# Attention layers laid anew: score products on row halves, and one softmax unit of four moved to ScalarE

## The chip, the core and the metric

The kernel runs on one core of one Trainium2 chip. The metric is the device time of one execution in microseconds; shown are the median and the spread of three runs. The trace is one further execution, recorded by the hardware profiler. Its span runs from the first to the last instruction.

## The reference, cut to what matters

The input `x` has 8 sequences of 512 tokens with 128 channels, in fp32. It is normalised, and two things are added to it: one layer of global attention, and six layers of local attention with a feed-forward part. The change touches only the second part:

```
for i in range(6):
    x = attn_layer(shift_tokens(x), Wqkv[i], q_scale[i], k_scale[i], Wo[i]) + x
    x = ffn_layer(shift_tokens(x), ln_g[i], ln_b[i], W1[i], b1[i], W2[i], b2[i]) + x

attn_layer: q, k, v = split(x @ Wqkv)            # 16 heads of 64
            q, k = l2norm(q) * qs, l2norm(k) * ksc; rotary with a scale
            sim = (q . k) * 8, masked             # windows of 32 queries, each sees 64 keys
            out = softmax(sim) @ v;  return out @ Wo
ffn_layer:  xn = (x - mean) / sqrt(var + 1e-5) * g + b   # over the 128 channels
            a, gate = split(xn @ W1 + b1);  return a * gelu(gate) @ W2 + b2
```

## The kernel before, in words

The program first runs the global attention (`global_attention_part`), then the layers (`layers_part`). An *item* is one sequence in one layer, so there are 48 items (6 layers times 8 sequences). A sequence of 512 tokens is four tiles `t` of 128 tokens, or 16 windows of 32. The 16 heads go in four *units* `g` of four heads each.

Work is laid in a software pipeline that is written out by hand. Each engine has a function `body(i, ...)`, called for one i after another. In it x_1, x_2 and so on are the items i-1, i-2 and so on, so one body does the projections of one item, the scores and softmax of the item before, the attention sum of the one before that, and so on. Nothing is scheduled at run time: each engine does its list in order and waits on semaphores, which are given by counts (`Tally`).

What one item costs, by engine:

- TensorE: 16 projections `project` (L980, 128x512, fp32, which the chip runs as two passes); sums of squares by head `square_sums` (L990); transposes that spread the key norms, `spread_norms` (L1018); scores (L1029); transposes of the tokens (L1038); `attend` (L1049), which multiplies the tokens by the probabilities; `combine` (L1061), 16 products with the folded value and output weights; `centred` (L1068) and `variance` (L1004) for the layer norm; `up` (L1078) and `down` (L1085).
- ScalarE: squares of the projections (L1308), widened norms (L1321), exponentials (L1325), copies out of PSUM (L1331, L1339), squares of the centred tokens (L1352), Gelu (L1359).
- VectorE: `products` of projections and rotary tables (L1165), an inverse square root in ten steps on the square sums (`norms`, L1178 and the helper at L58 to L65), masks, maxima, sums, 32x32 transposes of the probabilities (L1219), and the residual sums.
- GpSimd: rotations (L1411, L1412), sums of squares (L1417), and three passes over each unit's scores: less the maximum (L1421), times the query norm (L1428), times the inverse sum (L1433).
- SyncE: issues the DMAs which move queries and keys to the partitions where the scores need them (L896, L906), and the next layer's weights.

A score product before: the keys of two heads lie in a block-diagonal array `kbd`, half of it zeros, so that one product contracts over 128 rows and streams 128 columns (two heads of 64 keys). The 32 queries of a window are the stationary operand, so an instruction uses a 128x32 part of the array, and four windows (c = 0 to 3) can run beside each other.

PSUM: projections alternate between two banks `pj_ps`. All other products but `combine` and `down` take slots of a ring of two, `pair_ps`; a slot is handed on when the engine that reads it is done.

## Time and profile before

| what | value |
|---|---|
| median of three runs | 3470.89 us (3467.76 to 3474.08) |
| profiled execution, span | 3463.4 us |
| profiled execution's own time | not recorded apart; the fastest of the three runs is 4.4 us above its span, the median 7.5 us |
| granted TensorE clock, mean | 0.982 |
| PE busy | 3295.0 us, 95% |
| DVE busy | 2841.0 us, 82% |
| POOL busy | 2637.8 us, 76% |
| ACT busy | 1825.1 us, 53% |

Busy times are by engine, and they overlap. The span of a matmul in the trace includes its way through the array, so consecutive matmuls overlap, and a PE that is busy is not PE at its peak. In the chain of waits (the work that ended last, followed back from the end) each piece is the time between two starts or ends on the chain, so the pieces add up without overlap.

### The profile page before, as it was taken

What the parts mean: (1) busy time and instruction counts of PE and PEld (TensorE: products, weight loads), DVE (VectorE), ACT (ScalarE), POOL (GpSimd) and SP (SyncE); (2) the same over time, 40 slices, a digit from 0 to 9 for tenths busy, and PEclk for the clock granted to TensorE, in tenths of its full rate; (3) what the DMA queues carried; (4) which work ended last, traced back from release to release, by engine and by line L of the source; (5) the groups of instructions that cost most, each with busy time, mean ns of one, the idle gap of its engine ahead of it and who ended that gap; (6) DMA issues with size and microseconds to landing.
All of it is one profiled execution on the core that took longest, in us unless ns stands there. A gap on an engine that the chain in (4) does not pass through costs nothing.

```text
span 3463.4 us, 71935 instructions
## 1 busy us (share of the span) xinstructions
PE 3295.0 (95%) x27964; PEld 1634.9 (47%) x27964; DVE 2841.0 (82%) x3289; ACT 1825.1 (53%) x2684; POOL 2637.8 (76%) x1918
## 2 busy tenths in 40 slices
PE   6899976899999999999999999999999999999987
PEld 4333333454545454555545454555555454555443
DVE  6899937888888888888888888888888888888863
ACT  2578843455454555555454555555454555555442
POOL 3223228988888888888888888888888888888860
PEclk7899988999999999999999999999999999999999
DMA  6333133333333333333323333323333233333331
GB/s 211 81 61 64 37 103 78 74 74 74 81 73 83 77 72 72 85 81 75 80 68 77 76 85 78 72 70 86 81 73 79 71 77 76 86 75 74 74 75 30
DMA packets 178111, 270.05 MB, mean 78 GB/s; under 512 B 42480, under 2 KB 67056, under 8 KB 176112
## 3 DMA queue, kind: packets, MB, share of 16 engines
q1 hardware_dynamic: 174032, 251.03, 30.0%
q10 hardware_dynamic: 3744, 14.43, 1.2%
q8 instruction: 225, 3.69, 0.5%
q14 instruction: 110, 0.90, 0.1%
HBM read 44.43 MB, written 19.55 MB: 18 GB/s over the span
## 4 chain that ended last, share of the span: by engine, by line
PE 65%; DVE 5%; POOL 5%; SPq 4%; ACT 4%; issue 1%; DMA 1%; POOLq 0%; DVEq 0%; ACTq 0%
PE ly_to_ps L1061 19%; PE ly_pj_ps L980 14%; PE ly_pair_ps L1029 8%; PE ly_pair_ps L1049 7%; SPq L906 4%; PE ly_pair_ps L1078 4%; PE ly_to_ps L1085 4%; DVE ly_prod L1165 3%; ACT ly_u L1339 3%; PE ly_pair_ps L1018 2%; PE ly_nq_ps L990 2%; DMA ly_kbd<-ly_kr 1%; PE ly_pair_ps L1038 1%; POOL ly_kr L1412 1%; POOL ly_kr L1411 1%
## 5 line engine op out<-in xcount | busy, mean ns | idle before, releaser
L1165 DVE SCALAR_TENSOR_TENSOR ly_prod<-ly_pj_ps,ly_few,ly_tables 128x1024 f32<-128x1024 f32 x768 | 964.6, 1272 | 189.7 <-ACT ly_sq L1308 171.6
L1308 ACT ACTIVATE ly_sq<-ly_pj_ps 128x512 f32<-128x512 f32 x768 | 451.1, 602 | 745.6 <-PE ly_pj_ps L980 701.9
L980 PE MATMUL ly_pj_ps<-ly_xs,ly_wqk 128*128 128x512 f32 x1536 | 795.1, 615 | 34.2 <-DVE ly_prod L1165 21.8
L1061 PE MATMUL ly_to_ps<-ly_u,ly_mvo 128*128 128x512 f32 x1536 | 720.6, 598 | 0.2 <-DVE x_all L1238 0.2
L1417 POOL TENSOR_TENSOR ly_sq<-ly_sq 128x512 f32<-128x512 f32 x384 | 490.7, 1278 | 229.1 <-ACT ly_sq L1308 228.7
L1339 ACT COPY ly_u<-ly_pair_ps 128x1024 f32<-128x1024 f32 x384 | 378.7, 1013 | 239.0 <-PE ly_pair_ps L1049 239.0
L1421 POOL TENSOR_TENSOR ly_sx<-ly_sx,ly_smax 128x1024 f32<-128x1024 f32 x192 | 365.4, 1903 | 145.1 <-DVE ly_smax L1205 145.1
L980 PEld LDWEIGHTS ly_pj_ps<-ly_xs,ly_wqk 128*128 128x128 f32 x1536 | 268.8, 191 | 426.2 <-issue 291.5
L1061 PEld LDWEIGHTS ly_to_ps<-ly_u,ly_mvo 128*128 128x128 f32 x1536 | 277.1, 190 | 287.2 <-issue 287.2
L1049 PE MATMUL ly_pair_ps<-ly_pt,ly_xt 32*128 32x512 f32 x3072 | 383.9, 613 | 20.0 <-ACT ly_u L1339 13.0
L1029 PE MATMUL ly_pair_ps<-ly_kbd,ly_qp 128*32 128x128 f32 x12288 | 376.0, 276 | 24.2 <-DMA ly_kbd<-ly_kr 21.0
L1029 PEld LDWEIGHTS ly_pair_ps<-ly_kbd,ly_qp 128*32 128x32 f32 x12288 | 330.8, 111 | 142.8 <-issue 98.9
L1433 POOL TENSOR_TENSOR ly_sx<-ly_sx,ly_rsum 128x1024 f32<-128x1024 f32 x192 | 365.3, 1903 | 24.3 <-DVE ly_rsum L1213 24.3
L1428 POOL TENSOR_TENSOR ly_sx<-ly_sx,ly_rn 128x1024 f32<-128x1024 f32 x192 | 365.4, 1903 | 7.0
L497 DVE TENSOR_REDUCE ga_mx<-ga_f_ps 128x2 f32<-128x1024 f32 x256 | 299.5, 1220 | 32.0 <-PE ga_f_ps L331 31.6
L648 ACT ACTIVATE ga_pt<-ga_s_ps 128x512 f32<-128x512 f32 x512 | 277.7, 597 | 73.7 <-PE ga_s_ps L354 59.9
L1078 PE MATMUL ly_pair_ps<-ly_xn,ly_w1c 128*128 128x512 f32 x576 | 275.8, 601 | 4.7 <-ACT ly_u L1339 4.6
L1325 ACT ACTIVATE ly_sx<-ly_sx 128x1024 f32<-128x1024 f32 x192 | 203.3, 1059 | 120.7 <-POOL ly_sx L1428 120.2
L1191 DVE TENSOR_TENSOR ly_kr<-ly_kr,ly_pair_ps 128x1024 f32<-128x1024 f32 x192 | 232.9, 1213 | 32.5 <-PE ly_pair_ps L1018 32.4
L1198 DVE TENSOR_TENSOR ly_sx<-ly_pair_ps,ly_mask 128x1024 f32<-128x1024 f32 x192 | 232.9, 1213 | 24.7 <-PE ly_pair_ps L1029 14.9
L1049 PEld LDWEIGHTS ly_pair_ps<-ly_pt,ly_xt 32*128 32x128 f32 x3072 | 143.8, 184 | 224.7 <-issue 166.8
L1411 POOL TENSOR_TENSOR ly_kr<-ly_prod 128x512 f32<-128x512 f32 x192 | 244.6, 1274 | 4.2 <-DMA ly_kbd<-ly_kr 3.8
(122 smaller groups left out, 4351.8 us busy)
## 6 DMA issues: line engine op xcount, KB each, us to landing
ly_qp<-ly_qr SPq DMA_DIRECT2D x768, 128.0 KB, 2.3
ly_kbd<-ly_kr SPq DMA_DIRECT2D x1536, 64.0 KB, 2.0
ga_parts_dram<-ga_parts SPq DMA_DIRECT2D x16, 384.0 KB, 2.5
ga_qs<-ga_parts_dram SPq DMA_DIRECT2D x96, 64.0 KB
ga_ks<-ga_parts_dram SPq DMA_DIRECT2D x96, 64.0 KB
ly_wqk<-in_wqk SPq DMA_DIRECT2D x24, 256.0 KB, 3.4
ly_mvo<-mvo_dram SPq DMA_DIRECT2D x6, 1024.0 KB, 6.5
mvo_dram<-ga_pt ACTq DMA_DIRECT2D x4, 1024.0 KB, 6.1
```

Of the source, the lines that this page charges most:

```text
L980: pe.matmul(pj_ps[:, j % 2, :], wqk[:, g, j % TILES, :], xs[:, n % 2, WIN:], start=True, stop=True).then_inc(proj_ready.sem, 1)
L1029: last = pe.matmul(pair_ps[32 * c:32 * c + 32, k, t // 2, at:at + 128], qp[:, g, p, WIN * w:WIN * w + WIN], kbd[:, g % 2, p, :, WIN * w:WI ...
L1049: mm = pe.matmul(pair_ps[:, ks[c // 2], c % 2, :], xt[rows, late, t, :], pt[rows, t, :, late, :], start=(late == 0), stop=(late == 1), ski ...
L1061: last = pe.matmul(to_ps[:], mvo[:, h, :], u[:, :, :, h, :].rearrange("p t c q -> p (t c) q"), start=(h == 0), stop=(h == LH - 1))
L1078: pe.matmul(pair_ps[:, k, side, :], w1c[:, at:at + P], xn[:], start=True, stop=True).then_inc(h_ready.sem, 1)
L1165: dve.scalar_tensor_tensor(prod[:, k], pj_ps[:, j % 2, :].unsqueeze(1).to_broadcast([P, 2, N]), gains[:, n // B, k:k + 1], tables[:, table ...
L1308: act.activation(sq[:, k, :], pj_ps[:, j % 2, :], ACT.Square).then_inc(sq_done.sem, 1)
L1339: act.copy(u[:, k // 2, at:at + 2].rearrange("p c h q -> p c (h q)"), pair_ps[:, where["u", n, k]]).then_inc(u_copied.sem, 1)
L1417: pool.tensor_tensor(sq[:, 2 * (k % 2)], sq[:, 2 * (k % 2)], sq[:, 2 * (k % 2) + 1], ALU.add).then_inc(sq_added.sem, 1)
L1421: pool.tensor_tensor(sx[:, g % 2], sx[:, g % 2], smax[:, g % 2].unsqueeze(3).to_broadcast([P, T, 4, SPAN]), ALU.subtract).then_inc(s_less. ...
L1428: pool.tensor_tensor(sx[:, g % 2], sx[:, g % 2], rq.unsqueeze(3).to_broadcast([P, T, 4, SPAN]), ALU.mult).then_inc(s_scaled.sem, 1)
L1433: pool.tensor_tensor(sx[:, g % 2], sx[:, g % 2], rsum[:, g % 2].unsqueeze(3).to_broadcast([P, T, 4, SPAN]), ALU.mult).then_inc(p_ready.sem, 1)
```

## The change

The layers' part is written anew. The global attention part stands as it was.

- Scores: `kbd` is replaced by `kp` without zeros. A product now contracts over 64 rows (one head) and streams 64 columns; it uses a 64x32 part of the array. The row half z picks the head and the PSUM bank, the window c the column part. An item has 256 such products where it had 128. A unit is done in two parts, `scores(n, g, 0)` and `scores(n, g, 1)`, with other work between them.
- Queries go to their partitions by 8 DMAs a unit where there were 4, each of 32 partitions.
- Tokens: four transposes where there were eight. The copy shifted by a window is made by two DMAs from SBUF to SBUF.
- Layer norm: the product with the centring matrix, ScalarE's squares and the products for the variance go. The tokens are transposed (4 transposes) and VectorE takes mean and variance (4 BN_STATS, 4 BN_AGGR).
- Softmax unit 2: GpSimd's passes "less the maximum" and "times the query norm" go. VectorE makes a bias of 16 columns, and ScalarE does 16 exponentials by tile and head, with scale and bias.
- Squares have two sets of buffers, so that ScalarE can start a unit while the one before is still read.
- Weights `mvo` are loaded in four quarters, `w1c` and `w2` apart.
- All five bodies are written in a new order, and the items are numbered anew (projections are now at x_3, the feed-forward part at x_7).

```diff
--- before.py
+++ after.py
-        sq = sb("sq", [P, TILES, N])
+        sq = sb("sq", [P, 2, TILES, N])
...
-        kbd = sb("kbd", [P, 2, 2, 2, WIN + N])
+        kp = sb("kp", [P, 2, 2, WIN + N])
...
                 for p in range(2):
-                    for half in range(2):
-                        sp.dma_start(qp[64 * half:64 * half + 64, g, p], qr[64 * p:64 * p + 64, half]).then_inc(qp_loaded.sem, 16)
+                    for z in range(2):
+                        for half in range(2):
+                            src, dst = 64 * p + 32 * z, 64 * z + 32 * half
+                            sp.dma_start(qp[dst:dst + 32, g, p], qr[src:src + 32, half]).then_inc(qp_loaded.sem, 16)
...
+            def shift_tokens(n):
+                sp.wait_ge(xt_copied.sem, xt_copied.at(n, 1))
+                if n:
+                    sp.wait_ge(u_ready.sem, u_ready.at(n - 1, 2 * T))
+                sp.dma_start(xt[WIN:P, 0], xt[0:P - WIN, 1]).then_inc(xt_shifted.sem, 16)
+                sp.dma_start(xt[0:WIN, 0, 1:T], xt[P - WIN:P, 1, 0:T - 1]).then_inc(xt_shifted.sem, 16)
...
-            def variance(n):
-                pe.wait_ge(csq_done.sem, csq_done.at(n, 1))
-                pe.wait_ge(steps.sem, steps.at(n + LATE - 1, STEPS))
-                for t in range(T):
-                    last = pe.matmul(sq_sums[:, P + t:P + t + 1], csq[:, t * P:(t + 1) * P], mean, start=True, stop=True, skip_group_check=True)
-                last.then_inc(var_ready.sem, 1)
...
-            def scores(n, g):
-                k = slot(("scores", n, g), s_masked, s_masked.at(n, g + 1))
...
+            def scores(n, g, p):
+                if p == 0:
+                    slot(("scores", n, g), s_masked, s_masked.at(n, g + 1))
+                    pe.wait_ge(qp_loaded.sem, qp_loaded.at(n, 16 * 8 * (g + 1)))
+                    pe.wait_ge(kp_loaded[g % 2].sem, kp_loaded[g % 2].at(n, 16 * 8 * (g // 2 + 1)))
+                k = where["scores", n, g]
                 for t in range(T):
-                    for p in range(2):
-                        for c in range(4):
-                            w, at = 4 * t + c, 256 * (t % 2) + 128 * p
-                            last = pe.matmul(pair_ps[32 * c:32 * c + 32, k, t // 2, at:at + 128], qp[:, g, p, WIN * w:WIN * w + WIN],
-                                             kbd[:, g % 2, p, :, WIN * w:WIN * w + SPAN], start=True, stop=True, skip_group_check=True)
-                last.then_inc(s_ready.sem, 1)
+                    for c in range(4):
+                        for z in range(2):
+                            w, at, rows = 4 * t + c, SPAN * (T * p + t), slice(64 * z, 64 * z + 64)
+                            last = pe.matmul(pair_ps[32 * c:32 * c + 32, k, z, at:at + SPAN], qp[rows, g, p, WIN * w:WIN * w + WIN],
+                                             kp[rows, g % 2, p, WIN * w:WIN * w + SPAN], start=True, stop=True, skip_group_check=True)
+                if p:
+                    last.then_inc(s_ready.sem, 1)
...
-            def centred(n):
+            def turn_ffn_tokens(n):
                 pe.wait_ge(xf_done.sem, xf_done.at(n, 2))
-                k = slot(("xc", n), csq_done, csq_done.at(n, 1))
-                pe.matmul(pair_ps[:, k, 0, :], centre[:], xf[:], start=True, stop=True).then_inc(xc_ready.sem, 1)
+                k = slot(("turned", n), halves_done, halves_done.at(n, 1))
+                for t in range(T):
+                    last = pe.transpose(pair_ps[:, k, 0, t * P:(t + 1) * P], xf[:, t * P:(t + 1) * P], ident[:])
+                last.then_inc(xt_turned.sem, 1)
...
+            def token_halves(n):
...
+                for t in range(T):
+                    last = dve.bn_stats(halves[:, t, :], pair_ps[:, k, 0, t * P:(t + 1) * P])
+                last.then_inc(halves_done.sem, 1)
...
+            def score_bias(n, g):
...
+                dve.scalar_tensor_tensor(sbias[:, g % 2], smax[:, g % 2], -1.0, rq, ALU.mult, ALU.mult).then_inc(s_bias.sem, 1)
...
             def exponentials(n, g):
-                act.wait_ge(s_scaled.sem, s_scaled.at(n, g + 1))
-                act.activation(sx[:, g % 2], sx[:, g % 2], ACT.Exp).then_inc(p_exp.sem, 1)
+                if g in BY_TILE:
+                    act.wait_ge(s_bias.sem, s_bias.at(n, BY_TILE.index(g) + 1))
+                    for t in range(T):
+                        for h in range(4):
+                            at = 2 * LH * t + 4 * g + h
+                            last = act.activation(sx[:, g % 2, h, t], sx[:, g % 2, h, t], ACT.Exp, bias=sbias[:, g % 2, h, t:t + 1],
+                                                  scale=rn[:, n % 2, at:at + 1])
+                    last.then_inc(p_exp.sem, 1)
+                else:
+                    act.wait_ge(s_scaled.sem, s_scaled.at(n, BY_PASS.index(g) + 1))
+                    act.activation(sx[:, g % 2], sx[:, g % 2], ACT.Exp).then_inc(p_exp.sem, 1)
...
-                act.copy(xt[:].rearrange("p l t c -> p l (t c)"), pair_ps[:, where["xt", n]]).then_inc(xt_done.sem, 1)
+                act.copy(xt[:, 1].rearrange("p t c -> p (t c)"), pair_ps[:, where["xt", n], 0]).then_inc(xt_copied.sem, 1)
...
-                if x_2 is not None: queries(x_2, 2); next_wqk(x_2, 0)
...
+                if x_3 is not None: queries(x_3, 1); next_wqk(x_3, 0)
+                if x_4 is not None: keys(x_4, 3)
...
```

How TensorE's list moves, at the place where the first two units are scored. Before (L1029 is `scores`, L990 `square_sums`, L1049 `attend`, L1061 `combine`, L980 `project`, L1078 `up`):

```order
L1061 MATMUL ly_to_ps<-ly_u,ly_mvo 128x512 x4
L1029 MATMUL ly_pair_ps<-ly_kbd,ly_qp 32x128 x32
L990 MATMUL ly_nq_ps<-ly_sq,ly_heads 32x128 x8
L1061 MATMUL ly_to_ps<-ly_u,ly_mvo 128x512
L980 MATMUL ly_pj_ps<-ly_xs,ly_wqk 128x512
L1049 MATMUL ly_pair_ps<-ly_pt,ly_xt 128x512 x8
L980 MATMUL ly_pj_ps<-ly_xs,ly_wqk 128x512 x2
L1049 MATMUL ly_pair_ps<-ly_pt,ly_xt 128x512 x8
L980 MATMUL ly_pj_ps<-ly_xs,ly_wqk 128x512
L1029 MATMUL ly_pair_ps<-ly_kbd,ly_qp 32x128 x32
L1078 MATMUL ly_pair_ps<-ly_xn,ly_w1c 128x512 x2
```

And in the changed kernel (L1054 is `scores`, L1086 `combine`, L1010 `project`, L1041 `spread_norms`, L1104 and L1108 the two sides of `up`):

```order
L1086 MATMUL ly_to_ps<-ly_u,ly_mvo 128x512 x2
L1054 MATMUL ly_pair_ps<-ly_kp,ly_qp 32x64 x32
L1086 MATMUL ly_to_ps<-ly_u,ly_mvo 128x512
L1054 MATMUL ly_pair_ps<-ly_kp,ly_qp 32x64 x32
L1041 MATMUL ly_pair_ps<-ly_ident,ly_rnx 128x128 x4
L1086 MATMUL ly_to_ps<-ly_u,ly_mvo 128x512
L1010 MATMUL ly_pj_ps<-ly_xs,ly_wqk 128x512
L1054 MATMUL ly_pair_ps<-ly_kp,ly_qp 32x64 x32
L1104 MATMUL ly_pair_ps<-ly_xn,ly_w1c 128x512
L1054 MATMUL ly_pair_ps<-ly_kp,ly_qp 32x64 x32
L1108 MATMUL ly_pair_ps<-ly_xn,ly_w1c 128x512
```

A unit's 32 products have become two groups of 32 smaller ones, each with full-array products on both sides. Over one body the stretches of products on a part of the array go from 9 (eight separate places, one of them two stretches of different shape in a row) to 16 (fourteen places, two of them so).

ScalarE's list, before, from the second Gelu of a body (L1359) to the exponentials (L1325):

```order
L1359 ACTIVATE ly_hid<-ly_pair_ps,ly_w1c 128x512
L1308 ACTIVATE ly_sq<-ly_pj_ps 128x512
L1352 ACTIVATE ly_csq<-ly_pair_ps 128x512
L1308 ACTIVATE ly_sq<-ly_pj_ps 128x512
L1339 COPY ly_u<-ly_pair_ps 128x1024
L1308 ACTIVATE ly_sq<-ly_pj_ps 128x512
L1339 COPY ly_u<-ly_pair_ps 128x1024
L1308 ACTIVATE ly_sq<-ly_pj_ps 128x512
L1359 ACTIVATE ly_hid<-ly_pair_ps,ly_w1c 128x512
L1325 ACT_TABLE_LOAD
L1325 ACTIVATE ly_sx<-ly_sx 128x1024
```

In the changed kernel, from the widened norms (L1431) on; L1439 is the unit by tile and head, L1444 the other exponentials, L1472 Gelu, L1418 squares:

```order
L1431 COPY ly_rnx<-ly_rn 128x512 x2
L1439 ACT_TABLE_LOAD
L1439 ACTIVATE ly_sx<-ly_sx,ly_sbias,ly_rn 128x64 x16
L1418 ACTIVATE ly_sq<-ly_pj_ps 128x512
L1444 ACTIVATE ly_sx<-ly_sx 128x1024
L1431 COPY ly_rnx<-ly_rn 128x512
L1472 ACT_TABLE_LOAD
L1472 ACTIVATE ly_hid<-ly_pair_ps,ly_w1c 128x512
L1418 ACTIVATE ly_sq<-ly_pj_ps 128x512
L1431 COPY ly_rnx<-ly_rn 128x512
L1472 ACTIVATE ly_hid<-ly_pair_ps,ly_w1c 128x512
L1418 ACTIVATE ly_sq<-ly_pj_ps 128x512 x2
```

Gelu and the exponentials now change places twice in a body, so a body has four table loads where it had two.

SyncE's list before, where no weights are loaded (L906 is `keys`, L896 `queries`). One body is four of these rows, 48 DMAs; the fifth opens the next body:

```order
L906 DMA ly_kbd<-ly_kr 32x512 x16
L896 DMA ly_qp<-ly_qr 64x512 x8
L906 DMA ly_kbd<-ly_kr 32x512 x16
L896 DMA ly_qp<-ly_qr 64x512 x8
L906 DMA ly_kbd<-ly_kr 32x512 x16
```

And 66 of them after, from one pair of L924 and L925 to the next (L908 is `queries`, L918 `keys`, L924 and L925 the shifted tokens):

```order
L924 DMA ly_xt<-ly_xt 96x512
L925 DMA ly_xt<-ly_xt 32x384
L918 DMA ly_kp<-ly_kr 32x512 x16
L908 DMA ly_qp<-ly_qr 32x512 x8
L918 DMA ly_kp<-ly_kr 32x512 x8
L908 DMA ly_qp<-ly_qr 32x512 x8
L918 DMA ly_kp<-ly_kr 32x512 x8
L908 DMA ly_qp<-ly_qr 32x512 x16
L924 DMA ly_xt<-ly_xt 96x512
```

The keys' DMAs keep their number; the queries' double and the shift adds two.

## Rows read from the trace of the kernel before

**Rows 1.** Windows: length, busy PE, PEld, DVE, ACT, POOL (instructions), clock, DMA share, GB/s.
```profile
2004.39:2064.04 59.65, 59.25 (x509) 30.47 (x507) 50.99 (x58) 31.55 (x45) 52.21 (x37) 1.00 0.36 90
```
**Rows 2.** One line, once per item, window 1000:3300; first and last start.
```profile
L998 PE MATMUL ly_nq_ps<-ly_ident,ly_nsum x38: 272/273/273, 1046.0 to 3260.6; 128*128 128x128 f32 x38
```
**Rows 3.** Chain of waits, 2000:2070: start us, us, what.
```profile
2004.39 0.79 PE ly_nq_ps L1004 x8
2011.30 0.86 PE ly_pj_ps L980 x2
2012.16 0.87 PE ly_pair_ps L1018 x8
...
2022.91 1.88 PE ly_pair_ps L1029 x64
2024.80 0.44 PE ly_nq_ps L990 x16
2025.23 1.06 PE ly_to_ps L1061 x2
...
2027.15 1.94 PE ly_pair_ps L1049 x16
...
2048.82 0.97 PE ly_pair_ps L1068 x2
...
2056.21 3.63 PE ly_pair_ps L1029 x128
...
2064.04 0.79 PE ly_nq_ps L1004 x8
```
**Rows 4.** Timeline of PE, short windows: start us, us, engine line op xcount.
```profile
2022.84 0.32 PE L1029 MATMUL ly_pair_ps<-ly_kbd,ly_qp 128*32 128x128 f32 x4
...
202.06 0.38 PE L331 MATMUL ga_f_ps<-ga_ks,ga_qs 48*128 48x512 bf16 x2
```
**Rows 5.** Groups of instructions, shapes apart, 1000:3300: busy us, mean ns | idle.
```profile
L1029 PE MATMUL ly_pair_ps<-ly_kbd,ly_qp 128*32 128x128 f32 x9856 | 296.7, 274 | 5.2 <-DMA ly_kbd<-ly_kr 3.3
L1029 PEld LDWEIGHTS ly_pair_ps<-ly_kbd,ly_qp 128*32 128x32 f32 x9856 | 261.2, 110 | 100.2 <-issue 65.7 <-ACT ly_u L1339 33.7
...
L1004 PEld LDWEIGHTS ly_nq_ps<-ly_few,ly_csq 128*128 128x128 f32 x304 | 36.9, 192 | 0.0
```
**Rows 6.** The same view, the other engines.
```profile
L1421 POOL TENSOR_TENSOR ly_sx<-ly_sx,ly_smax 128x1024 f32<-128x1024 f32 x154 | 293.1, 1903 | 92.5 <-DVE ly_smax L1205 92.5
...
L1325 ACT ACTIVATE ly_sx<-ly_sx 128x1024 f32<-128x1024 f32 x154 | 163.1, 1059 | 86.0 <-POOL ly_sx L1428 85.6
...
L1325 ACT ACT_TABLE_LOAD x38 | 48.8, 1283 | 0.7
...
L1331 ACT COPY ly_xt<-ly_pair_ps 128x1024 f32<-128x1024 f32 x38 | 38.2, 1006 | 0.0
...
L1352 ACT ACTIVATE ly_csq<-ly_pair_ps 128x512 f32<-128x512 f32 x38 | 22.7, 597 | 14.7 <-PE ly_pair_ps L1068 14.7
...
L1178 DVE SCALAR_TENSOR_TENSOR ly_nq_ps<-ly_nq_ps,ly_eps 128x132 f32<-128x132 f32 x38 | 11.2, 293 | 0.0
...
L1314 ACT COPY ly_nsum<-ly_nq_ps 128x128 f32<-128x128 f32 x38 | 10.1, 265 | 72.9 <-PE ly_nq_ps L990 72.9
```
**Rows 7.** The same view, VectorE in 0:560, the global attention part.
```profile
L461 DVE BATCH_NORM_STATS2 ga_stats<-ga_xt 128x6 f32<-128x128 f32 x32 | 6.4, 276 | 0.4 <-DMA ga_xt<-in_x 0.4
...
L465 DVE BATCH_NORM_AGGREGATE ga_mv<-ga_stats 128x2 f32<-128x6 f32 x32 | 2.5, 152 | 0.1
```
**Rows 8.** Chain of waits, 3300:3464: SyncE's queue in a run of issues.
```profile
3358.59 0.59 SPq L906
3359.23 0.59 SPq L906
```
**Rows 9.** DMA issues: KB each, median us from issue to landing.
```profile
ly_qp<-ly_qr SPq DMA_DIRECT2D x768, 128.0 KB, 2.3
```

569 lines of the change are left out of this document (322 added, 247 removed).

## The prediction, made before the changed kernel was run

> **What bounds the kernel now.** I read the busy times by engine first, then one body of the chain of waits, then the groups by shape, and last the single instructions where the new shapes have no row. In one steady body of 59.65 us TensorE is busy for 59.25 us, at the full clock, VectorE for 50.99, GpSimd for 52.21 and ScalarE for 31.55 [rows 1]. The 38 marks of the once-per-item transpose lie 2214.6 us apart from first to last, which is 37 periods of 59.85 us [rows 2]. There are 48 items, so 47 such periods, about 2813 us, hold most of the span; the rest is the global attention, which is not touched, and the two ends.
>
> Busy time of TensorE counts each product's way through the array, so it doesn't say how much work there is. The chain gives real prices [rows 3]: a full product of 512 columns (two passes) 0.86 us; a 128x128 transpose 0.109 us (0.87 for 8); one unit of scores about 1.78 us (1.88 for 64 passes, 3.63 for 128, less some 0.09 at the entry); four a unit's sums of squares (16 passes) 0.44; one tile of `attend` 1.94, of which 4 rounds of 0.43 are streaming; the centring product 0.97; the variance 0.79. A pair of passes behind a stretch on a part of the array costs 1.06 instead of 0.86, and `attend` 1.94 instead of 1.72: each place where TensorE goes over to part-array products and back costs 0.2 us, so 0.1 us a switch.
>
> Work of one item before: 41 full products (16 projections, 16 combine, 6 up, 3 down) 35.3; centring 1.0; 29 transposes 3.2; variance 0.8; sums of squares 1.8; attend 6.9; scores 7.1; 17 switches 1.7. Sum 57.8 us. The period is 59.85, so TensorE really waits about 2.0 us an item. It is the bound, and VectorE (8.7 us spare) and GpSimd (7.4 us spare) are covered by it.
>
> **The change part by part.**
>
> TensorE. Centring goes (-1.0) and variance goes (-0.8). Four transposes of tokens go and four for the layer norm come: 0. Switches go from 17 to 30 (+1.3), as the fourteen places of the new list against eight show.
>
> The scores are the large term, and no row shows a 64x32 product. An item has 512 passes of 64 columns where it had 256 of 128. Streaming of one pass halves. What counts is how many run side by side. Now the passes start in fours: four with a mean of 274 ns lie within 0.32 us [rows 4, 5], so their starts are under 10 ns apart, and a group of four comes every 0.11 us (3.54 us for 32 groups) [rows 3]. Products on two row groups also start together: two within 0.38 us, each about as long as that [rows 4]. The new code puts the two row halves in different banks and the windows in four column parts, so eight parts can be filled. If they are, 64 groups of eight take half of 0.11 us each, and scores fall from 7.1 to 3.6 us. With only four side by side it would be 128 groups of 0.055 us, again 7.1. And a loss is possible: if passes started no faster than the average of now, one in 28 ns (3.54 us over 128), the 512 would take 14 us. I take 3.7 us, a little above the half since each part starts anew, because the starts within a group leave room: eight at 7 ns are 0.056 us.
>
> Does the load of the weights, 110 ns [rows 5], rather than the streaming of 128 columns set the 0.11 us? The variance products say no: their loads last 192 ns each and yet eight passes take 0.79 us, 0.10 us each [rows 3, 5]. Loads overlap.
>
> Sum of TensorE: 35.3 + 3.2 + 1.8 + 6.9 + 3.7 + 3.0 = 53.9 us, 3.9 less than before.
>
> The Trainium skill has a rule against this change ("TensorE: Matmul & The Clock Gate", Back-to-back issue gap, and the floor in Part 1): starts never come closer than about 25 ns, however few the columns. By it the 512 passes would take 12.8 us, an estimate from that page, and the change would lose. The rows above go against it for products on different parts of the array; the same page says in its part on row and column tiling that such products start about 4 ns apart.
>
> VectorE. Added: 4 BN_STATS at 0.20 us in a row (0.28 alone) and 4 BN_AGGR at 0.08 (0.15 alone) [rows 7], 1.1 to 1.7; two more small instructions (bias, variance) at up to 0.29 [rows 6], 0.5. The first step of the norms is only split. 51.0 becomes 52.6 to 53.2 us. This was covered by TensorE's 59.85; it stays covered only while the period is above 53.2, and the reserve falls from 8.7 to about 4.
>
> GpSimd. Two passes of one unit go, 1.9 us each [rows 6]: 52.2 becomes 48.4. Since it wasn't the bound this gives nothing directly; it shortens the way from maxima to exponentials.
>
> ScalarE. Out: squares of centred tokens 0.60, half of the token copy 0.40, one exponential 1.06. In: 16 activations of 64 columns. The nearest row is 128 columns in 265 ns; with the slope up to 1024 columns (1006 ns) that is 0.21 each, and with scale and bias from memory I allow 0.30: 3.4 to 4.8. Two more table loads of 1.28: 2.6 [rows 6]. 31.6 becomes 35.5 to 36.9 of some 57: covered. What stands behind the 16 is squares of the next projection, so each body TensorE may find its two projection banks full for a few us; it has combine products in between.
>
> SyncE. DMAs go from 48 to 66 an item. In a run of issues one leaves every 0.64 us [rows 8], so its queue needs 42 us where it needed 31. It is not in the sum as long as its 15 us of slack lie in the right places. Bytes hardly change. The two shift DMAs stand ahead of 34 others for the next item's keys and queries.
>
> Two sets of squares and weights in quarters: they can only remove waits, at layer borders 5 times and within the 2.0 us of waits. I cost them at nothing, since that is where the coming waits are charged.
>
> Period: 53.9 of work and waits. They were 2.0 with 8.7 us spare on VectorE; with half of that I take 2.9. 56.8 us, 3.05 less. Over 47 periods 143 us, and 2 at the ends (less to clear, shorter units): 145. The profiled execution's span becomes 3463.4 - 145 = 3318; the median of the runs lies 7.5 above it: 3326 us.
>
> **The rivals.**
>
> A, the forecast: eight parts run side by side. With waits from 1.5 to 4.8 us the period is 55.4 to 58.7, the time 3260 to 3415. Chance 0.70.
>
> B: only four of the new products run side by side. Scores stay at 7.1, work is 57.3, the period with 2.5 of waits 59.8, and the time 3466, between 3430 and 3480. For it: no row shows row halves and column parts used at once. Against: each of the two is shown. 0.14.
>
> C, slower: SyncE's queue. Queries of a unit need 8 issues, 5.1 us, and 2.3 us to land [rows 8, 9], 7.4 where it was 4.8, and GpSimd may not write the next unit's queries (there is one `qr`) until then. In the new order `keys` of an older item, 5.1 us, stand between two `queries`, and four rows of 8 to 16 follow each other behind the shift. If SyncE reaches two of the four `queries` a full `keys` late and GpSimd has cover for half, the item gets 5.2 us longer: 62.0, and 3463.4 + 101 + 7.5 = 3572. It decides once the lateness that reaches TensorE passes 3.05 us an item; the queue's slack of 15 us in all speaks against that. 0.12.
>
> D, slower: passes start no closer than the present mean of 28 ns. Scores take 14 us, work 64, the period about 66.5, the time 3780. This is the way in which the floor named above would come out. Rows 4 speak against it. 0.04.
>
> **How the numbers follow.** What can be told from no change is 0.2%, 7 us. A is faster nearly whole (0.69); B splits into 0.05 faster, 0.06 the same, 0.03 slower; C and D are slower. Faster 0.74, same 0.07, slower 0.19. The time is A's, 3326. The range goes down to 3255 (waits of 1.4 us) and up to 3480, which takes in B and leaves C and D outside. A alone would be 3260 to 3415.
>
> **What would show it.** The scores' chain pieces: about 0.45 us for a part of 64 passes means A, 0.9 B, 1.8 D. One pass group every 0.055 us in the timeline. The once-per-item transpose every 56.8 us. VectorE's busy time near 53 us a body, GpSimd's 48.4. Under C, GpSimd's rotations wait for the DMAs to `qp`, and SPq has a large share of the chain. The forecast is wrong if the period is above 59, or if the scores take the half and the waits grow by more than 3 us, which would mean that VectorE or the order of the lists, not the work of TensorE, sets the time.

## The result

The changed kernel takes 3459.16 us (median of five runs, 3447.84 to 3464.22), beside 3470.89 us (3467.76 to 3474.78) for the kernel before on the same chip. The ratio is 0.9957, with a 95% interval of 0.9942 to 0.9972: faster by 0.43%, or 12 us. The forecast was a gain of 145 us, 3326 us. The direction is right and the time lies in the range, but the size is missed by a factor of twelve. One execution of one kernel below (the changed kernel without the operands, its profiled one) ran at a lower granted clock, 0.85 in the steady part, and took 3720.26 us; its period is compared with no other.

From the page of the changed kernel: span, busy times and the chain that ended last (by engine, then by line):

```profile
span 3457.9 us, 97667 instructions
...
PE 3231.5 (93%) x39772; PEld 1480.3 (43%) x39772; DVE 2884.0 (83%) x3767; ACT 2095.5 (61%) x3446; POOL 2462.8 (71%) x1822
...
PE 47%; DVE 10%; ACT 9%; issue 6%; SPq 6%; POOL 3%; DMA 3%; DVEq 0%; ACTq 0%; POOLq 0%
PE ly_pj_ps L1010 13%; PE ly_pair_ps L1074 10%; ACT ly_sx L1439 7%; SPq L918 6%; PE ly_pair_ps L1054 5%; PE ly_to_ps L1116 3%; PE ly_to_ps L1086 3%; PE ly_pair_ps L1108 3%; PE ly_nq_ps L1020 3%; PE ly_pair_ps L1104 3%; DMA ly_kp<-ly_kr 2%; DVE ly_kr L1275 2%; DVE ly_sx L1282 2%; ACT L1439 2%; DVE ly_nq_ps L1262 1%
```

and the chain of the kernel before, by engine:

```profile
PE 65%; DVE 5%; POOL 5%; SPq 4%; ACT 4%; issue 1%; DMA 1%; POOLq 0%; DVEq 0%; ACTq 0%
```

TensorE holds only 47% of the chain, where it held 65%, though it is busy for 93% of the span. VectorE, ScalarE and SyncE's queue are in the chain with 25%, where they had 13%. The transpose that runs once per item (it was [rows 2]), and the windows view of the steady part (length, busy PE, PEld, DVE, ACT, POOL, clock, DMA share, GB/s):

```profile
L1028 PE MATMUL ly_nq_ps<-ly_ident,ly_nsum x38: 327/328/330, 1049.8 to 3250.4; 128*128 128x128 f32 x38
```
```profile
1000.00:3300.00 2300.00, 2236.13 (x28976) 1051.98 (x28982) 2008.05 (x2582) 1446.17 (x2326) 1884.37 (x1317) 1.00 0.33 82
```

2200.6 us over 37 periods is 59.48 us an item, where it was 59.85 and 56.8 was forecast. By period, VectorE works 51.9 us, ScalarE 37.4, GpSimd 48.7. Nothing is over its limit, so the loss is in waits and in the work of TensorE itself.

One body of the chain of waits shows the wait (start us, us, what). It is the longest body of the window, 61.65 us from one L1028 to the next, with the longest wait, so its order is typical and its sizes are not. It begins with the last transpose of one item and ends at the scores of unit 1 of that same item; the exponentials in between are those of the item ahead of it, which stand before it in ScalarE's list:

```profile
2001.39 0.27 PE ly_nq_ps L1028
...
2003.15 0.78 DVE ly_sbias L1302
...
2008.69 0.61 ACT ly_rnx L1431
...
2009.32 1.28 ACT L1439
...
2010.62 2.76 ACT ly_sx L1439 x8
...
2013.62 2.42 ACT ly_sx L1439 x7
...
2017.20 1.22 DVE ly_kr L1275
2018.42 0.02 issue
2018.43 0.51 SPq L918
...
2024.04 2.71 DMA ly_kp<-ly_kr
```

The steps are: the norms on VectorE (L1302 is the new bias product, and a mask addition stands among the steps), the widening of the norms, a table load, the 16 exponentials of unit 2 (L1439), the probability sums, the scaling of unit 1's keys (L1275), eight issues on SyncE's queue (L918), and the transfer. One of the eight issues took 1.62 us here; the others took 0.51 to 0.60. At 2026.89 TensorE starts the scores that need it, and from there to the next L1028 at 2063 the chain holds almost only TensorE. So the chain closes once in this body. Whether it sets the period in all of them is what the first experiment tests. The two waits that belong to it (engine, line, waited for: us in total, times, longest):

```profile
DVE ly_rsum L1308 <- ACT ly_sx L1439: 97.9, 39, 2.7
...
PE ly_pair_ps L1054 <- DMA ly_kp<-ly_kr: 53.1, 37, 2.5
```

The wait ahead of these scores is there in each of the 37 bodies. From the last pass before them to their first, TensorE takes 0.52 us at the least in the kernels below and 2.01 us in the mean here: 1.49 us an item too long. The kernel before had 0.14 us of gaps that were over 0.35 us too long, at all places together.

### The profile page after: what moved, and what is told of

Same layout as the page of the kernel before. It is cut to its first block, busy times and chain, and to the rows that moved or that the text cites. A ratio compares the mean times of both kernels' runs of the same rounds, so it can differ in the third digit from the quotient of the medians.

```text
span 3457.9 us, 97667 instructions
## 1 busy us (share of the span) xinstructions
PE 3231.5 (93%) x39772; PEld 1480.3 (43%) x39772; DVE 2884.0 (83%) x3767; ACT 2095.5 (61%) x3446; POOL 2462.8 (71%) x1822
## 4 chain that ended last, share of the span: by engine, by line
PE 47%; DVE 10%; ACT 9%; issue 6%; SPq 6%; POOL 3%; DMA 3%; DVEq 0%; ACTq 0%; POOLq 0%
PE ly_pj_ps L1010 13%; PE ly_pair_ps L1074 10%; ACT ly_sx L1439 7%; SPq L918 6%; PE ly_pair_ps L1054 5%; PE ly_to_ps L1116 3%; PE ly_to_ps L1086 3%; PE ly_pair_ps L1108 3%; PE ly_nq_ps L1020 3%; PE ly_pair_ps L1104 3%; DMA ly_kp<-ly_kr 2%; DVE ly_kr L1275 2%; DVE ly_sx L1282 2%; ACT L1439 2%; DVE ly_nq_ps L1262 1%
## 5 line engine op out<-in xcount | busy, mean ns | idle before, releaser
L1010 PE MATMUL ly_pj_ps<-ly_xs,ly_wqk 128*128 128x512 f32 x1536 | 810.9, 620 | 31.0 <-DMA ly_wqk<-in_wqk 15.0
L1418 ACT ACTIVATE ly_sq<-ly_pj_ps 128x512 f32<-128x512 f32 x768 | 454.0, 599 | 559.5 <-PE ly_pj_ps L1010 557.0
L1086 PE MATMUL ly_to_ps<-ly_u,ly_mvo 128*128 128x512 f32 x1536 | 760.6, 599 | 2.4 <-DVE x_all L1336 2.4
L1010 PEld LDWEIGHTS ly_pj_ps<-ly_xs,ly_wqk 128*128 128x128 f32 x1536 | 267.4, 193 | 375.8 <-issue 259.8
L1054 PEld LDWEIGHTS ly_pair_ps<-ly_kp,ly_qp 64*32 64x32 f32 x24576 | 274.6, 106 | 350.0 <-issue 223.7
L1054 PE MATMUL ly_pair_ps<-ly_kp,ly_qp 64*32 64x64 f32 x24576 | 336.8, 226 | 82.0 <-DMA ly_kp<-ly_kr 77.8
L1531 POOL TENSOR_TENSOR ly_sx<-ly_sx,ly_smax 128x1024 f32<-128x1024 f32 x144 | 274.1, 1904 | 175.5 <-DVE ly_smax L1294 175.2
L1086 PEld LDWEIGHTS ly_to_ps<-ly_u,ly_mvo 128*128 128x128 f32 x1536 | 273.0, 190 | 266.4 <-issue 257.9
L1308 DVE TENSOR_REDUCE ly_rsum<-ly_sx 128x16 f32<-128x1024 f32 x192 | 233.2, 1215 | 137.6 <-ACT ly_sx L1439 116.7
L1472 ACT ACTIVATE ly_hid<-ly_pair_ps,ly_w1c 128x512 f32<-128x512 f32 x144 | 99.1, 688 | 359.1 <-PE ly_pair_ps L1104 358.0
L1520 POOL TENSOR_TENSOR ly_qr<-ly_prod 128x512 f32<-128x512 f32 x192 | 244.4, 1273 | 98.0 <-DMA ly_qp<-ly_qr 94.3
L1538 POOL TENSOR_TENSOR ly_sx<-ly_sx,ly_rn 128x1024 f32<-128x1024 f32 x144 | 278.7, 1935 | 13.9
L1439 ACT ACTIVATE ly_sx<-ly_sx,ly_sbias,ly_rn 128x64 f32<-128x64 f32 x768 | 259.7, 426 | 1.5 <-DVE ly_sbias L1302 0.9
L1275 DVE TENSOR_TENSOR ly_kr<-ly_kr,ly_pair_ps 128x1024 f32<-128x1024 f32 x192 | 233.3, 1215 | 31.0 <-PE ly_pair_ps L1041 29.6
```

The source lines that it names most:

```text
L1010: pe.matmul(pj_ps[:, j % 2, :], wqk[:, g, j % TILES, :], xs[:, n % 2, WIN:], start=True, stop=True).then_inc(proj_ready.sem, 1)
L1054: last = pe.matmul(pair_ps[32 * c:32 * c + 32, k, z, at:at + SPAN], qp[rows, g, p, WIN * w:WIN * w + WIN], kp[rows, g % 2, p, WIN * w:WIN ...
L1086: last = pe.matmul(to_ps[:], mvo[:, 4 * (h // 4) + BESIDE[h % 4], :], u[:, :, :, h, :].rearrange("p t c q -> p (t c) q"), start=(h == 0), ...
L1275: dve.tensor_tensor(kr[:, g], kr[:, g], pair_ps[:, where["keys", n, g], 0, :].unsqueeze(1).to_broadcast([P, 2, N]), ALU.mult).then_inc(key ...
L1418: act.activation(sq[:, g % 2, k, :], pj_ps[:, j % 2, :], ACT.Square).then_inc(sq_done.sem, 1)
L1439: last = act.activation(sx[:, g % 2, h, t], sx[:, g % 2, h, t], ACT.Exp, bias=sbias[:, g % 2, h, t:t + 1], scale=rn[:, n % 2, at:at + 1])
```

## The experiments

All times are medians, beside the kernel before on the same chip (3469 to 3477 us in every group). Parts of the output that an experiment leaves out are named in its expectation.

| kernel | us | ratio to before, 95% interval | period, us |
|---|---|---|---|
| changed kernel | 3459.16 | 0.9957 [0.9942, 0.9972] | 59.48 |
| keys first | 3407.59 | 0.9824 [0.9801, 0.9846] | 58.46 |
| unit 2 by pass, like the others | 3393.37 | 0.9777 [0.9756, 0.9797] | 58.06 |
| a unit's two parts in a row | 3486.47 | 1.0040 [1.0026, 1.0054] | 60.22 |
| before, with row halves | 3566.60 | 1.0277 [1.0232, 1.0321] | 61.7 |
| both edits | 3389.54 | 0.9779 [0.9755, 0.9804] | 58.06 |
| keys first, one exponential | 3390.96 | 0.9779 [0.9759, 0.9798] | 58.11 |
| both edits, full rows | 3441.28 | 0.9927 [0.9907, 0.9948] | 59.32 |
| both edits, 32 columns | 3373.49 | 0.9723 [0.9702, 0.9744] | 57.64 |
| both edits, half by half | 3391.15 | 0.9756 [0.9740, 0.9771] | 58.05 |
| keys first, no operands | 3394.29 | 0.9766 [0.9746, 0.9787] | 58.11 |
| as changed, no operands | 3382.58 | 0.9752 [0.9735, 0.9768] | not compared |
| keys first, scale alone | 3382.04 | 0.9755 [0.9739, 0.9771] | 57.98 |

**Keys first.** Only VectorE's list changes: the scaling of unit 1's keys no longer stands behind sums that wait for ScalarE.

```diff
-                if x_5 is not None: prob_sums(x_5, 2)
                 if x_4 is not None: scale_keys(x_4, 1)
+                if x_5 is not None: prob_sums(x_5, 2)
```

> The changed kernel with one line moved on VectorE: the second unit's scale_keys of an item now stands ahead of the sums of unit 2 of the item before, which wait for ScalarE's 16 exponentials. Theory 1 (a chain that closes once an item sets the period: norms, widened norms, table load and 16 exponentials of 5.4 us, the sums, the keys that stand behind them in VectorE's list, 8 key DMAs, scores of unit 1, where TensorE waits 1.4 to 1.5 us an item): that wait goes, period 58.0 to 58.4 instead of 59.5, ratio to before 0.975 to 0.983. Theory 2 (TensorE's own work is larger than forecast and its waits are of the usual size, so another wait takes the place of this one): ratio 0.993 to 0.998, like the changed kernel's 0.9957.

Measured: 3407.59 us, 52 us less from two lines that change places. The scores' wait for keys falls from 53.1 us in 37 cases to

```profile
PE ly_pair_ps L1054 <- DMA ly_kp<-ly_kr: 7.9, 11, 1.5
```

Nothing of TensorE's own work has changed. The closed chain is shown. It is shortened here, not gone: TensorE still holds only 48% of this kernel's chain, and its period is 0.4 us above that of the next kernel.

**Unit 2 by pass.** `BY_TILE` is empty, `score_bias` goes, and GpSimd does the two passes for unit 2 as for the other three.

```diff
-BY_TILE = (2,)
+BY_TILE = ()
-                if x_4 is not None: score_bias(x_4, 2)
-                if x_5 is not None: less_max(x_5, 3); scale_scores(x_5, 3)
+                if x_5 is not None: less_max(x_5, 2); scale_scores(x_5, 2); less_max(x_5, 3); scale_scores(x_5, 3)
```

> The changed kernel with the softmax unit 2 done as the other three: two GpSimd passes (3.8 us) at the start of its list and one exponential of 1.06 us in place of VectorE's bias and 16 exponentials (5.4 us). Theory 1: exponentials of unit 2 end about as early or 0.5 us earlier, VectorE's bias (0.8 us) is gone from its norms, ratio 0.985 to 0.996. Theory 2: GpSimd is back at 52 us of 59, nothing gained for TensorE: 0.996 to 1.005. If the moved unit is what pays for the change, this kernel is slower than before, above 1.002.

Measured: 3393.37 us, 66 us less than the changed kernel, more than expected. The windows row shows what is traded:

```profile
1000.00:3300.00 2300.00, 2275.24 (x29755) 1072.41 (x29731) 2008.22 (x2588) 1308.53 (x1765) 2051.94 (x1409) 1.00 0.34 83
```

GpSimd goes up to 51.8 us of a period of 58.06, and no wait of TensorE's products ends with it. ScalarE's exponentials wait for it 46.9 us in the window, which the kernel before did for 85.6. TensorE's share of the chain goes from 47% to 70%:

```profile
PE 70%; SPq 6%; POOL 4%; DMA 2%; issue 2%; DVE 1%; ACT 0%; DVEq 0%; POOLq 0%
```

The unit of four on ScalarE unloads an engine that had room, and puts 5.4 us and a bias product into the one chain that had none.

**A unit's two parts in a row.** The two parts of every unit stand side by side in TensorE's list, 128 passes without another product between them. For unit 3 it is the second part that moves, up to the first, ahead of the sums by token (L1028).

> The changed kernel with the two parts of each unit's scores side by side: 4 places on part of the array fewer. Theory 2: a place costs about 0.24 us on TensorE, so 1.0 us an item, ratio 0.978 to 0.985, less what a longer block delays. Theory 1: TensorE waits for the keys anyway, so the saved time is waited away: 0.993 to 1.000.

Measured: 3486.47 us, slower than before. TensorE's places got cheaper (the smallest times of its stretches, added up as explained below, fall from 57.6 to 56.3 us), but new waits of 4.0 us an item took more than that:

```profile
DVE ly_nq_ps L1240 <- PE ly_nq_ps L1028: 106.5, 38, 4.7
...
PE ly_pair_ps L1054 <- issue: 51.7, 29, 2.8
...
PE ly_pair_ps L1104 <- DVE ly_sx L1278: 39.0, 31, 1.6
```

VectorE's norms now wait 2.8 us each time, since the second part of unit 3 stands ahead of the sums they need, and TensorE waits in its turn behind a mask addition, 1.1 us an item. The line between is another thing, and the larger one, 1.4 us an item by this line and 1.6 by the starts: in 30 of 37 bodies TensorE stands still within the 128 passes of unit 3 or just behind them, nearly always for 1.7 to 3.0 us, and the profile names nothing that it waits for ("issue"). The place wanders from pass 128 down to pass 83, one or two passes from one body to the next, so it is no wait that is written in the list. Its cause is open. With parts of 64 passes the changed kernel has three such stops in 37 bodies. The clock may have a share too: 0.972 to 0.978 was granted over these executions, 0.976 to 0.979 over those of the changed kernel. So the run doesn't price the splitting by itself, as it moves waits too.

**The kernel before, with row halves alone.**

```diff
...
-                            w, at = 4 * t + c, 256 * (t % 2) + 128 * p
-                            last = pe.matmul(pair_ps[32 * c:32 * c + 32, k, t // 2, at:at + 128], qp[:, g, p, WIN * w:WIN * w + WIN],
-                                             kbd[:, g % 2, p, :, WIN * w:WIN * w + SPAN], start=True, stop=True, skip_group_check=True)
+                            for z in range(2):
+                                w, at, rows = 4 * t + c, SPAN * (T * p + t), slice(64 * z, 64 * z + 64)
+                                last = pe.matmul(pair_ps[32 * c:32 * c + 32, k, z, at:at + SPAN], qp[rows, g, p, WIN * w:WIN * w + WIN],
+                                                 kbd[rows, g % 2, p, WIN * w:WIN * w + SPAN], start=True, stop=True, skip_group_check=True)
...
```

> The kernel before with only the score products changed: row halves, keys without zeros, 8 query DMAs a unit instead of 4, scores of a unit in one piece of 128 passes. Old order of all lists. A piece of 128 passes should take 1.2 to 1.4 us instead of 1.78: 1.6 to 2.3 us an item less on TensorE. Theory 2: the old order waits only 2.0 us an item, so most of it comes through: ratio 0.970 to 0.980. Rival: SyncE's queue (64 DMAs an item in an order that isn't laid for it) and the later landing of queries eat it: 0.99 to 1.02.

Measured: 3566.60 us, 2.8% slower than before, the period 61.70 us and not 59.85. The pieces did get shorter: a unit's stretch from its first start to the next product takes 1.41 us at the least, where it took 1.77. Two kinds of wait stand against that. One is SyncE's queue, near to the mechanism of rival C. The chain of waits from one scaling of keys to the scores (columns as above):

```profile
2032.24 1.23 DVE ly_kr L1195
...
2033.49 0.51 SPq L909
...
2044.18 3.93 DMA ly_kbd<-ly_kr
...
2048.24 1.73 PE ly_pair_ps L1033 x90
```

Sixteen issues of keys (L909) in a row hold SyncE for 10.7 us before the last transfer leaves. TensorE waits 2.56 us for it here, about the longest such wait of the window. All of them together, beside the other kind:

```profile
PE ly_pair_ps L1033 <- issue: 62.0, 44, 2.5
...
PE ly_pair_ps L1033 <- DMA ly_kbd<-ly_kr: 15.2, 28, 2.6
```

The waits for keys come to 0.4 us an item, the stops without a named cause to 1.7, and 1.6 of that lies within the 256 passes of two units in a row, at a place that again wanders, by 11 or 12 passes from body to body. So it is mostly these stops and not SyncE's queue that make this kernel slower; stops of this kind are rare where the parts are of 64 passes. What stops TensorE was not tried.

**Both edits that gained.**

> The changed kernel with both edits that gained when made alone: the scaling of unit 1's keys goes ahead of the probability sums on VectorE (alone 3407.59 us), and unit 2 takes the way of the other units through GpSimd (alone 3393.37 us). Theory 1, both edits shorten one closed chain (norms, exponentials, sums, keys, SyncE's issues, scores of unit 1): the second kernel left 0.18 us an item before the scores of unit 1, so at most 0.18 x 47 = 8 us are still to be had; expected 3383 to 3396 us. Theory 2, the two gains have separate causes and add up: 3393 - 63 = about 3330 us, expected 3315 to 3350 us.

Measured: 3389.54 us, period 58.06, the same as unit 2 by pass alone. The gains don't add up: both shorten the same chain, and once it no longer closes there is next to nothing more to gain from it. This kernel computes all of the reference and beats both kernels: 2.2% faster than before, 2.0% faster than the changed one. Unit 2 by pass alone does as well within the interval.

**Keys first, and one exponential for unit 2.**

```diff
-                    for t in range(T):
-                        for h in range(4):
-...
+                    act.activation(sx[:, g % 2], sx[:, g % 2], ACT.Exp, scale=0.001).then_inc(p_exp.sem, 1)
```

> The changed kernel with the keys-first edit (alone 3407.59 us), and unit 2's 16 exponentials by tile and head made one activation of 128x1024 (it leaves out that unit's scaling and bias by row, so its output is another; score_bias still runs on VectorE). One of 128x1024 takes 1.06 us on ScalarE where the sixteen take 5.4 us, so ScalarE loses 4.3 us an item. Theory 1, with the keys ahead the length of unit 2's exponentials is still in a chain (they hold back the probability sums on VectorE, and through them its products): expected 3380 to 3398 us. Theory 2, what is left between this kernel and the one without the unit of four is VectorE's bias product (0.80 us) in the chain of the norms, which stays here: expected 3402 to 3412 us.

Measured: 3390.96 us, as theory 1 has it. The length of the sixteen is the whole difference between the keys-first kernel and the one with both edits; the bias product on VectorE, which stays here, costs nothing that can be seen once the chain is open.

**Full rows.** In the kernel with both edits:

```diff
-                        for z in range(2):
-                            w, at, rows = 4 * t + c, SPAN * (T * p + t), slice(64 * z, 64 * z + 64)
-...
+                        w, at = 4 * t + c, 2 * SPAN * t
+                        last = pe.matmul(pair_ps[32 * c:32 * c + 32, k, p, at:at + 2 * SPAN], qp[:, g, p, WIN * w:WIN * w + WIN],
+                                         kp[:, g % 2, :, WIN * w:WIN * w + SPAN], start=True, stop=True, skip_group_check=True)
```

> The kernel with both edits, but each unit's scores as 64 passes over all 128 rows with 128 moving columns, four side by side, as the kernel before has them, in place of 128 passes over 64 rows with 64 columns (it sums two heads into one score, so its output is another; SyncE's eight DMAs a unit and all else stay). It prices the row halves. Before, a unit's piece took 1.78 us, so 7.1 us an item; after, two pieces of 0.79 us and their entry, 6.3 to 6.7 us an item with the entries of the second parts. Theory 1, TensorE bounds this kernel and the price is the difference of the work: 4.9 to 5.1 us of passes by mean start to start against 7.1, so +2.0 to +2.2 us an item, +90 to +105 us: expected 3475 to 3500 us. Theory 2, the row halves give hardly anything, since passes of 64 columns are started no faster than one in 11 ns after the first 32: +0.6 us or less an item, expected 3385 to 3425 us.

Measured: 3441.28 us, 52 us more, between the two. One part of a unit in the chain of waits, with full rows:

```profile
2007.80 1.01 PE ly_pair_ps L1053 x32
2008.81 1.06 PE ly_to_ps L1085 x2
2009.87 1.01 PE ly_pair_ps L1053 x32
```

and with row halves:

```profile
2075.11 0.79 PE ly_pair_ps L1054 x53
2076.96 0.80 PE ly_pair_ps L1054 x53
```

So a part costs 1.01 us by the old products and 0.79 by the new, and 0.22 us x 8 = 1.8 us an item is what the row halves save. Their effect on the period is 1.26 us (59.32 against 58.06), as 0.5 us of other time comes back. My reckoning of +2.0 in the expectation compared the passes of the new parts with whole units of the old, entries and exits left out.

**32 columns.** In the kernel with both edits each pass moves `WIN` in place of `SPAN` columns, from item 8 on.

> The kernel with both edits, but from item 8 on each pass of the scores moves 32 columns in place of 64 (it leaves out half of the scores). Theory 1, the rate of about one pass in 11 ns after the first 32 is that at which the passes are handed to the array, whatever they move: a part's piece stays at 0.79 us, the time within 0.2% of the kernel with both edits. Theory 2, the rate is set by the columns that move: 64 columns at 2.4 GHz are 26.7 ns on eight places, 3.3 ns a pass, and with 32 columns the piece falls, by up to a third (0.79 to about 0.5 us), 8 parts an item, 40 items: 40 to 90 us faster than the kernel with both edits.

Measured: 3373.49 us, 16 us less, between the two again, and the starts of the 64 passes of a part say why (ns from one start to the next, read one by one; the first 31 gaps, the two in the middle of the part, the last 30):

```
64 columns:  7 7 6 7 7 6 7 33 7 7 6 7 7 6 7 9 ...   28 56   8 17 16 17 17 11 5 11 6 11 6 11 5 ...
32 columns:  6 7 7 6 7 7 6 6 7 7 6 7 5 2 5 1 ...    77 32   9 16 17 17 0 16 0 17 0 17 0 16 0 ...
```

The first 32 passes take 0.238 us with 64 columns and 0.163 with 32. The other 32 take 0.40 us with either. They begin with a pause, 84 ns over two gaps with 64 columns and 109 with 32; the 30 gaps behind it take 0.32 and 0.29 us. So the first half of a part is bound by what moves. The second is bound mostly by something else: a pause, and then two passes in 17 ns, nearly whatever they move. Expectations of a single limit for all 64 passes were both wrong. A part's stretch falls by 0.10 us, 0.8 us an item, and the period only by 0.42: the other half comes back as other time. Stops within a part, like those above, come to 0.20 us an item here and to 0.08 in the kernel with both edits.

**Half by half.** The loops over `c` and `z` change places.

> The kernel with both edits, its eight passes side by side written in another order: the four of the upper rows first, then the four of the lower rows, in place of upper and lower by turns. With 32 moving columns the first 32 passes of a part took 0.163 us in place of 0.238, the other 32 the same 0.40 us. Theory 1, the later 32 passes of a part go at the rate at which passes are handed over, so the order of the places makes no difference: first to last start of a part 0.64 us, time within 0.2% of 3389.54 us. Theory 2, the pairs that alternate between the row halves hinder each other (they share the 32 columns of the array and their output partitions): the later half of a part changes by over 0.1 us, 8 parts an item, so by over 35 us in the time, to either side.

Measured: 3391.15 us, first to last start 0.642 us as before, the same pattern. The order of the eight places has no part in it. That passes 33 to 64 come at the pace of their hand-over fits all three kernels, but it is argued and not shown, and what it is that ends the fast pace at the 32nd pass wasn't tried.

**Keys first, sixteen exponentials without operands by partition; with the scale alone.**

```diff
-..., ACT.Exp, bias=sbias[:, g % 2, h, t:t + 1],
-                                                  scale=rn[:, n % 2, at:at + 1])
+..., ACT.Exp, scale=0.001)
```

With the scale alone, `scale=rn[...]` stays and only the bias goes.

> The changed kernel with the keys-first edit (alone 3407.59 us), its 16 exponentials by tile and head with a constant scale and no bias in place of one of each by partition (it leaves out unit 2's scaling and bias). Theory 1, the 0.34 us that each takes of ScalarE's time is that of any activation of 128x64, so they still take 5.3 to 5.5 us and the time stays within 0.2% of 3407.59 us. Theory 2, the two operands by partition are read ahead of each activation and make up the part above the 0.21 us of the prediction's lower bound: 16 x 0.13 = 2 us an item less on ScalarE, and about half of the 17 us that one activation in place of sixteen brought: 3396 to 3401 us.

> The kernel with the keys-first edit, unit 2's 16 exponentials with the scale by partition alone and no bias (it leaves out the bias). With both operands by partition the starts are 331 ns apart, with none 146 ns. Theory 1, each operand costs alike: 235 to 245 ns apart. Theory 2, the scale alone makes up all of it, or nothing of it: 331 or 146 ns apart. Time in every case between 3390 and 3410 us.

The group of the activation in three kernels (keys first; no operands; scale alone), busy us and mean ns:

```profile
L1439 ACT ACTIVATE ly_sx<-ly_sx,ly_sbias,ly_rn 128x64 f32<-128x64 f32 x624 | 211.1, 426 | 0.5
```
```profile
L1439 ACT ACTIVATE ly_sx<-ly_sx 128x64 f32<-128x64 f32 x624 | 95.5, 241 | 0.4
```
```profile
L1439 ACT ACTIVATE ly_sx<-ly_sx,ly_rn 128x64 f32<-128x64 f32 x640 | 157.2, 334 | 1.4 <-DVE ly_sbias L1302 0.9
```

426, 241, 334 ns, and 331, 146, 239 ns from start to start: each operand by partition costs 92 or 93 ns, and the sixteen take 5.41, 2.45 or 3.93 us. Without operands the time is 13 us below that of the keys-first kernel, 3394.29 (20 us by the ratios, as the two ran on different chips); with the scale alone 3382.04, lower than expected. The last two can't be told apart by their ratios to before (0.9766 and 0.9755, intervals overlap).

**The changed kernel as it is, without the operands.** The same edit, VectorE's list untouched.

> The changed kernel as it is, without the keys-first edit, its 16 exponentials by tile and head with a constant scale and no bias (it leaves out unit 2's scaling and bias). They then take 2.45 us from first start to last end in place of 5.41 us, at the same place of the closed chain of norms, exponentials, sums, keys, SyncE's issues and the scores of unit 1. Theory 1, this chain sets the period: it is shortened by 3.0 us, which is more than the 1.5 us an item that the scores of unit 1 waited, so the wait ends as with the keys-first edit or lower (0.1 to 0.4 us), and the time falls to 3390 to 3412 us. Theory 2, the chain is held by something else in it (the norms' steps, the keys, the issues) and the exponentials have slack before the sums: the time falls only by what their length gave with the keys first, 13 us, to 3440 to 3450 us.

Measured: 3382.58 us over all four executions, 77 us less than the changed kernel, from 3.0 us taken out of the chain. The three without a profile took 3380.28 to 3384.60. With the chain closed the three microseconds are worth 77 us (71 by the ratios); with the keys already ahead the same edit is worth 13 to 20. This is the plainest sign that the chain, not the sum of ScalarE's work, was what set the time. The time is a little below the expected window. By the ratios it is that of the keys-first kernel without operands (0.9752 and 0.9766, intervals overlap); the rest isn't explained.

## Why the prediction was wrong

**Bound by TensorE, with waits of half as much again: this step failed.** I sized the coming waits (2.9 us) by VectorE's reserve, and never followed a chain through the new lists. VectorE's reserve is nearly as it was forecast (51.9 us of 59.48), and yet TensorE waits. To tell work from waits, take TensorE's list in stretches of like products, each from its first start to the first start of the next stretch, take the smallest time of each over the bodies, and add them up: 59.62 us before, 57.61 in the kernel with both edits. So before had 0.24 us of waits, the changed kernel has 1.87 over the same work, and the kernel with both edits 0.45. The waits grew by 1.6 us, where the forecast let them grow by 0.9. The difference between 59.48 and the 58.06 of the kernel with both edits, 1.42 us or 67 us in all, is the closed chain.

**ScalarE "covered": wrong in the place that mattered.** The 16 activations were forecast at 0.21 to 0.30 us each, 3.4 to 4.8 in all, taken from rows of instructions without such operands plus a guess; they take 0.34, 5.41 us. The Trainium skill ("ScalarE: Activation LUTs", What ACT_TABLE_LOAD costs) states that each operand by partition adds about 93 ns to an activation, and an estimate from its figures for one of 64 columns with two of them is 0.33 us from start to start; the trace agrees with 0.331. I named squares of the next projection as what stands behind the sixteen, and not the probability sums on VectorE, behind which stood the scaling of the next keys. Had I listed who is queued behind each waiting instruction, the swap of the first experiment would have been visible before any run.

**Scores, 7.1 to 3.7 us: right mechanism, a quarter of the size. This term failed too.** Eight parts do run side by side, 7 ns apart, as forecast A has it. But the pass group every 0.055 us nearly holds (0.058) for only 32 passes. The other 32 of a part take 0.40 us, so the part's chain piece is 0.79 us, not 0.45. B (0.9) was nearer to the piece than A, for a reason neither had. Rows 4 and 5 showed pieces of four passes and couldn't show a rate over 64. Against D: the mean from start to start is 10.2 ns in a part, not 28. By stretches the scores went from 7.17 to 6.29 us: 0.9 less, where 3.4 less were forecast.

**The layer norm's side and the switches.** Centring and variance do go (0.93 and 0.81 us, 1.8 forecast). The token copies' transposes fall from 8 to 4 (0.87 to 0.49) and four come (0.53), near to the nothing that was forecast. The other stretches rise by 0.5, mostly products that now stand beside smaller ones, where 1.3 were forecast for switches. With the scores TensorE's work falls by 2.0 us where 3.9 were forecast. In 47 periods that is 89 us short. The scores' term alone falls short by 2.5 us an item; the switches give 0.6 of that back.

**The base.** TensorE's work before was put at 57.8 and is 59.62, so waits before were 0.2 and not 2.0. The full products take 37.2 us (35.3 in the sum), `attend` 7.95 (6.9), the sums of squares 2.25 (1.8): 3.4 more, where 1.7 were allowed for 17 switches, so a switch of sizes was priced at half of what it costs there. That alone moves no time, but it made the waits look like something of which a change could take half.

**VectorE, GpSimd.** 52.6 to 53.2 us forecast for VectorE, 51.9 found. BN_STATS 0.22, BN_AGGR about 0.09 in a row, as forecast. The bias product was put at up to 0.29 and takes 0.80 (below). GpSimd 48.4 forecast, 48.7 found. That this relief "gives nothing directly" was right, and "it shortens the way from maxima to exponentials" wrong: the way is now a bias product of 0.8, a table load of 1.28 and 5.4 of exponentials against 3.8 and 1.06, and it lies behind the norms.

**Rival C.** Not the cause as priced: GpSimd's rotations do wait for the query transfers (73.0 us in 38 cases), but no piece of that wait stands in the part of the chain shown above. What SyncE's queue costs with keys is real but small in the old order with row halves (0.4 us an item for the keys there, as shown), and eight issues of 0.64 us are 5.1 us of the closed chain, 5.6 in the body shown.

**The account.** Forecast 56.8, found 59.48, 2.68 us apart or 126 us in 47 periods: 1.42 is the closed chain; of the other 1.26, the work lies 3.71 above the forecast sum and the waits of the kernel with both edits (0.45) lie 2.45 below. Told as changes, the work fell by 2.0 in place of 3.9 and the waits grew by 1.6 in place of 0.9. The last 7 us are the ends.

## What to carry to other kernels

When an engine is 93% busy and holds only half of the chain, look for the loop that closes once per item: write down, for every wait that a change adds or lengthens, what is queued behind it on its own engine, and follow that through the DMAs to the engine that bounds. Moving work to an engine with room is a loss if its place there lies in that loop; here a gain of 12 us became one of 77 by giving GpSimd its two passes back. And price small instructions with their own operands and products with their own number in a row, since a rate read from four doesn't hold for 64. Before you merge stretches of small products into longer ones, look in the trace for stops inside them that nothing releases.
